# Two expert MLP stages of a four-layer transformer: first product with the weights stationary, copied per tile by VectorE

### Which function is being tuned?

```python
# third layer: x_flat is 2048 x 128, 8 experts, 2 per token, HIDDEN = 512
shared = silu(x_flat @ shared_w1.T) @ shared_w2.T
gate_logits = x_flat @ gate_w.T
top_k_gates, top_k_idx = jax.lax.top_k(gate_logits, 2)
top_k_gates = jax.nn.softmax(top_k_gates, axis=1)
h = jnp.einsum('td,ehd->teh', x_flat, experts_w1)
expert_out = jnp.einsum('teh,edh->ted', jax.nn.silu(h), experts_w2)
y = shared + (expert_out weighted by the gates)

# fourth layer: 7 routed experts, 1 per token, and a shared one; H = 256
z = x_MD @ w1_D2H                 # 128 -> 512
a, bgate = jnp.split(z, 2, axis=-1)
h = jax.nn.silu(bgate) * a        # 256 wide
y = y + g * (h @ w2_HD)
```

### What was edited?

The first product is computed turned: each 128 x 128 piece of the expert's first weights is the stationary operand and the turned rows are the moving one, so that the result has the hidden units on its partitions. `turn_h` and VectorE's copy behind it are gone; ScalarE (third layer) or VectorE's multiply (fourth) writes `hidT` straight from PSUM. VectorE reads the expert's number and copies its 128 x 512 weights into one of two fixed places (`w1_tile`), one tile ahead. `second` runs one tile behind `first`, with two banks for its result, and ScalarE copies the next tile's turned rows ahead of the Silu.

```diff
--- before.py
+++ after.py
@@ -309,7 +309,7 @@
 
 
 
-        hid = [RH[:, i * 512:(i + 1) * 512] for i in range(2)]
+        w1_tile = [RH[:, i * 512:(i + 1) * 512] for i in range(2)]
         gate = [RH[:, 1024 + i * 384:1024 + (i + 1) * 384] for i in range(2)]
         hidT = [RH[:, 1792 + i * 512:1792 + (i + 1) * 512].rearrange("p (j t) -> p j t", j=4) for i in range(2)]
 
@@ -390,8 +390,9 @@
                                                              "sh_psum sh_gated sh_ready so_psum shared_done".split())
 
         mT_psum, mT_ready = sem("mT_psum"), sem("mT_ready")
-        m1_psum, g_ready, h_ready = sem("m1_psum"), sem("g_ready"), sem("h_ready")
-        hT_psum, hT_ready, m2_psum, m2_done = sem("hT_psum"), sem("hT_ready"), sem("m2_psum"), sem("m2_done")
+        w1_ready = sem("w1_ready")
+        m1_psum, g_ready = sem("m1_psum"), sem("g_ready")
+        hT_ready, m2_psum, m2_done = sem("hT_ready"), sem("m2_psum"), sem("m2_done")
         nat_loaded = [sem(f"nat_loaded{i}") for i in range(4)]
         written = sem("written")
 
@@ -1164,9 +1165,7 @@
 
             def pe_mlp(r):
                 w, nj = r.width, r.width // P
-                tr, out_b = TR_BANK, Y_BANK
-                h_bank = [[bank[0], bank[1]], [bank[2], bank[3]]]
-                t_bank = [bank[4], bank[5]]
+                tr, out_b = TR_BANK, [bank[4], bank[5]]
 
                 def turn(it, s):
                     i = 4 * it + s
@@ -1180,30 +1179,24 @@
                 def expert(it, s):
                     return pe.value_load(texp_i[0:1, ds(4 * it + s, 1)], min_val=0, max_val=E - 1)
 
-                def first(it, s, e):
+                def first(it, s):
                     i = 4 * it + s
                     pe.wait_ge(mT_ready, r.at + i + 1)
                     if not isinstance(it, int) or i >= 2:
 
-                        pe.wait_ge(h_ready, r.at + i - 1)
-                    mm(h_bank[s % 2][0][:, :], mxT[s % 2][:, :], r.w1[:, ds(e * 512, 512)], start=True, stop=True).then_inc(m1_psum, 1)
-
-                def turn_h(it, s):
-                    i = 4 * it + s
-                    pe.wait_ge(h_ready, r.at + i + 1)
-                    if not isinstance(it, int) or i >= 2:
                         pe.wait_ge(hT_ready, r.at + i - 1)
-                    for j in range(nj):
-                        last = tp(t_bank[s % 2][:, j * P:(j + 1) * P], hid[s % 2][:, j * P:(j + 1) * P], ident[:, :])
-                    last.then_inc(hT_psum, 1)
+                    pe.wait_ge(w1_ready, r.at + i + 1)
+                    for j in range(4):
+                        last = mm(bank[s % 2][:, j * P:(j + 1) * P], w1_tile[s % 2][:, j * P:(j + 1) * P], mxT[s % 2][:, :], start=True, stop=True)
+                    last.then_inc(m1_psum, 1)
 
                 def second(it, s, e):
                     i = 4 * it + s
                     pe.wait_ge(hT_ready, r.at + i + 1)
-                    if not isinstance(it, int) or i > 0:
-                        pe.wait_ge(m2_done, r.at + i)
+                    if not isinstance(it, int) or i >= 2:
+                        pe.wait_ge(m2_done, r.at + i - 1)
                     for j in range(nj):
-                        last = mm(out_b[:, 0:D], hidT[s % 2][:, j, :], r.w2[:, ds(e * w + j * P, P)], start=(j == 0), stop=(j == nj - 1))
+                        last = mm(out_b[s % 2][:, 0:D], hidT[s % 2][:, j, :], r.w2[:, ds(e * w + j * P, P)], start=(j == 0), stop=(j == nj - 1))
                     last.then_inc(m2_psum, 1)
 
 
@@ -1219,22 +1212,20 @@
                     read(0)
                     for s in range(4):
                         if runs(s):
-                            first(it, s, e[s])
-
-                        read(*((1, -2), (2, -1), (3,), ())[s])
+                            first(it, s)
+
+                        read(*((1, -1), (2,), (3,), ())[s])
                         if runs(s + 1):
                             turn(it, s + 1)
                         if runs(s - 1):
-                            turn_h(it, s - 1)
-                        if runs(s - 2):
-                            second(it, s - 2, e[s - 2])
+                            second(it, s - 1, e[s - 1])
                 whole = r.tiles // 4
                 turn(0, 0)
                 steps(0)
 
                 with pe.Fori(1, whole if r.tiles % 4 else whole - 1) as it:
                     steps(it)
-                for it in range(whole if r.tiles % 4 else whole - 1, (r.tiles + 1) // 4 + 1):
+                for it in range(whole if r.tiles % 4 else whole - 1, r.tiles // 4 + 1):
                     steps(it)
 
             def narrow_kv(L):
@@ -1615,20 +1605,20 @@
                     act.wait_ge(m1_psum, r.at + i + 1)
                     if r.gated:
                         if not isinstance(it, int) or it > 0:
-                            act.wait_ge(h_ready, r.at + i - 1)
-                        a(gate[s][:, 0:w], h_bank[s][0][:, w:2 * w], ACT.Silu).then_inc(g_ready, 1)
+                            act.wait_ge(hT_ready, r.at + i - 1)
+                        a(gate[s][:, 0:w], bank[s][:, w:2 * w], ACT.Silu).then_inc(g_ready, 1)
                     else:
                         if not isinstance(it, int) or it > 0:
-                            act.wait_ge(hT_psum, r.at + i - 1)
-                        a(hid[s][:, 0:w], h_bank[s][0][:, 0:w], ACT.Silu).then_inc(h_ready, 1)
+                            act.wait_ge(m2_psum, r.at + i - 1)
+                        a(hidT[s][:, 0:nj, :], bank[s][:, 0:w].rearrange("p (j t) -> p j t", j=nj), ACT.Silu).then_inc(hT_ready, 1)
                 act.preload_act_table(ACT.Silu)
 
                 def steps(it):
                     for s in range(2):
                         i = 2 * it + s
-                        bend(it, s)
                         if not isinstance(i, int) or i + 1 < r.tiles:
                             turned(*((it, 1) if s == 0 else (it + 1, 0)))
+                        bend(it, s)
                 turned(0, 0)
                 steps(0)
                 with act.Fori(1, r.tiles // 2 - 1) as it:
@@ -2086,42 +2076,45 @@
 
             def dve_mlp(r):
                 w, nj = r.width, r.width // P
-                h_bank = [[bank[0], bank[1]], [bank[2], bank[3]]]
-                t_bank = [bank[4], bank[5]]
+                out_b = [bank[4], bank[5]]
+
+                def fetch(it, s):
+
+                    i = 2 * it + s
+                    if not isinstance(it, int) or it > 0:
+                        dve.wait_ge(m1_psum, r.at + i - 1)
+                    e = dve.value_load(texp_i[0:1, ds(2 * it + s, 1)], min_val=0, max_val=E - 1)
+                    v.tensor_copy(w1_tile[s], r.w1[:, ds(e * 512, 512)]).then_inc(w1_ready, 1)
 
                 def multiply(it, s):
                     i = 2 * it + s
                     dve.wait_ge(g_ready, r.gates0 + i + 1)
                     if not isinstance(it, int) or it > 0:
-                        dve.wait_ge(hT_psum, r.at + i - 1)
-                    tt(hid[s][:, 0:w], h_bank[s][0][:, 0:w], gate[s][:, 0:w], ALU.mult).then_inc(h_ready, 1)
-
-                def turned(it, s):
-                    i = 2 * it + s
-                    dve.wait_ge(hT_psum, r.at + i + 1)
-                    if not isinstance(it, int) or it > 0:
                         dve.wait_ge(m2_psum, r.at + i - 1)
-                    v.tensor_copy(hidT[s][:, 0:nj, :], t_bank[s][:, 0:w].rearrange("p (j t) -> p j t", j=nj)).then_inc(hT_ready, 1)
+                    tt(hidT[s][:, 0:nj, :], bank[s][:, 0:w].rearrange("p (j t) -> p j t", j=nj),
+                       gate[s][:, 0:w].rearrange("p (j t) -> p j t", j=nj), ALU.mult).then_inc(hT_ready, 1)
 
                 def finish(it, s):
                     i = 2 * it + s
                     dve.wait_ge(m2_psum, r.at + i + 1)
                     if not isinstance(it, int) or it > 0:
                         dve.wait_ge(stored[s], r.stored0 + 16 * it)
-                    v.tensor_copy(row_out[s][:, :], Y_BANK[:, 0:D]).then_inc(m2_done, 1)
+                    v.tensor_copy(row_out[s][:, :], out_b[s][:, 0:D]).then_inc(m2_done, 1)
 
                 def steps(it):
                     for s in range(2):
                         i = 2 * it + s
-                        if not isinstance(i, int) or 1 <= i <= r.tiles:
-                            turned(*((it - 1, 1) if s == 0 else (it, 0)))
+                        if not isinstance(i, int) or i + 1 < r.tiles:
+                            fetch(*((it, 1) if s == 0 else (it + 1, 0)))
                         if r.gated and (not isinstance(i, int) or i < r.tiles):
                             multiply(it, s)
-                        if not isinstance(i, int) or 2 <= i <= r.tiles + 1:
-                            finish(it - 1, s)
+                        if not isinstance(i, int) or 1 <= i <= r.tiles:
+                            finish(*((it - 1, 1) if s == 0 else (it, 0)))
+                fetch(0, 0)
                 steps(0)
```

(3 more changed lines are left out.)

### Where does the old version spend its time?

The page is one execution under the profiler, slowest core; times in us unless marked ns, Lnnn a source line. Parts: engine busy times, 40 slices in busy tenths (PEclk is TensorE's granted clock), DMA queues, the critical chain, the costliest instruction groups (busy, mean ns, idle before and its releaser), DMA issues.

```text
span 1174.3 us, 16913 instructions
## 1 busy us (share of the span) xinstructions
PE 927.2 (79%) x5265; PEld 670.0 (57%) x5266; DVE 567.4 (48%) x1683; ACT 467.2 (40%) x1024; POOL 348.9 (30%) x441
## 2 busy tenths in 40 slices
PE   5989998898995678867789936949894788966870
PEld 4546676653584566654578825726663577844440
DVE  2236566600013676765677734013334788664331
ACT  4755544474633343333256614312331345521220
POOL 5012233073024554240023210731224443005125
PEclk8999999898997798998889976969997689979895
DMA  7634542116544142220000004311111100001112
GB/s 240 208 106 148 175 141 65 37 48 243 220 141 112 40 105 75 75 70 1 1 1 2 1 20 152 134 45 49 45 48 39 26 14 10 1 1 43 47 43 74
DMA packets 90270, 89.39 MB, mean 76 GB/s; under 512 B 10168, under 2 KB 77500, under 8 KB 87740
## 3 DMA queue, kind: packets, MB, share of 16 engines
q1 hardware_dynamic: 76675, 45.94, 13.4%
q0 software_dynamic: 9104, 21.25, 5.9%
q10 hardware_dynamic: 4424, 21.34, 4.8%
HBM read 50.01 MB, written 37.22 MB: 74 GB/s over the span
## 4 chain that ended last, share of the span: by engine, by line
PE 60%; DVE 13%; POOL 7%; ACT 6%; issue 6%; DMA 4%; ACTq 2%; SPq 1%; POOLq 0%; DVEq 0%
PE psum L892 6%; PE psum L905 6%; PE psum L1189 6%; PE psum L1050 5%; PE psum L965 5%; PE psum L921 4%; POOL rows L769 4%; PE psum L1206 4%; PE psum L1037 3%; PE psum L942 2%; PE psum L1197 2%; PE psum L1332 2%; POOL got L789 2%; PE psum L1025 2%; ACTq L1724 2%
## 5 line engine op out<-in xcount | busy, mean ns | idle before, releaser
L700 POOL TENSOR_TENSOR PN<-RA,rs_w 128x616 f32<-128x616 f32 x64 | 80.1, 1254 | 208.6 <-DVE rs_w L1877 208.3
L1406 ACT ACTIVATE RH<-psum 128x384 f32<-128x384 f32 (+6 forms) x236 | 103.1, 478 | 94.3 <-PE psum L1037 43.6
L769 POOL DMA_INDIRECT rows<-XN,to_row x80 | 77.0, 962 | 128.0 <-DVE texp L2042 104.6
L2104 DVE COPY RH<-psum 128x512 f32<-128x512 f32 (+1 forms) x62 | 37.0, 597 | 110.3 <-PE psum L1197 110.2
L921 PE MATMUL psum<-R,xnT 128*128 128x308 f32 x256 | 83.1, 464 | 8.5 <-DVE RA L1870 5.9
L892 PE MATMUL psum<-RH,CT 97*128 97x512 f32 (+1 forms) x160 | 83.0, 650 | 7.3 <-ACT RH L1406 3.5
L1050 PE MATMUL psum<-RH,R 128*72 128x128 f32 x640 | 84.4, 282 | 0.0
L1876 DVE TENSOR_REDUCE rs<-RA 128x8 f32<-128x616 f32 x64 | 50.4, 787 | 66.6 <-ACT RA L1467 66.6
L1406 ACT ACTIVATE R<-psum 128x385 f32<-128x385 f32 (+2 forms) x114 | 59.6, 528 | 49.1 <-issue 19.7
L796 POOL DMA_DIRECT2D outs<-row_out x62 | 33.6, 541 | 148.1 <-DVE row_out L2111 148.1
L1050 PEld LDWEIGHTS psum<-RH,R 128*72 128x72 f32 x640 | 77.0, 151 | 0.0
(11 more groups left out here) (275 smaller groups left out, 1846.2 us busy)
## 6 DMA issues: line engine op xcount, KB each, us to landing
RP<-u SPq DMA_DIRECT2D x32, 576.0 KB, 4.2
u<-RV ACTq DMA_DIRECT2D x10, 1024.0 KB, 4.2
u<-RM ACTq DMA_DIRECT2D x8, 1024.0 KB, 4.9
RW<-in_L_ffn_w_dram SPq DMA_DIRECT2D x16, 256.0 KB, 3.0
R<-in_L_ffn_experts_w_dram SPq DMA_DIRECT2D x16, 256.0 KB, 3.1
outs<-row_out POOLq DMA_DIRECT2D x62, 64.0 KB, 1.8
rows<-zero_tile POOLq DMA_DIRECT2D x1, 2560.0 KB, 20.9
R<-in_L_ffn_Wl_ND2H_dram SPq DMA_DIRECT2D x1, 2048.0 KB, 9.7
```

The costliest lines, as they stand in the source:

```text
L700: g.tensor_tensor(by_key, z, spread(rs, 2, NK), ALU.mult).then_inc(pn_ready, 1)
L769: g.indirect_dma_start(R.rows[:, :], bass.IndirectOffsetOnAxis(ap=to_row[k][:, t:t + 1], axis=0), XN[:, t * D:(t + 1) * D], None).then_inc ...
L1406: return a(o, i, ACT.Copy)
```

### How fast was the old version?

| | before |
|---|---|
| median of 3 runs | 1167.65 us |
| lowest and highest run | 1161.4 and 1173.79 us |
| the profiled execution, its own time | 1176.05 us |
| its span in the trace | 1174.3 us |
| mean granted TensorE clock | 0.889 |
| PE busy / DVE busy / ACT busy / POOL busy | 79% / 48% / 40% / 30% |
| third layer's expert tiles | about 778 to 892 us |
| fourth layer's expert tiles | about 1087 to 1143 us |

### What happened to the run time?

| | before | after |
|---|---|---|
| median | 1170.72 us | 1140.01 us |
| lowest and highest run | 1161.4 and 1176.74 | 1139.55 and 1141.12 |
| span of the profiled execution | 1174.3 us | 1139.5 us |
| first tile's first product, third layer | 778.45 us | 770.72 us |
| third layer's stage | 116.3 us | 97.0 us |

The account below looks back on a forecast made before the run. TensorE was taken to set the pace in both expert stages. From 1167.65 us, 22 (third layer), 8 (fourth) and 1 (shorter pipelines) came off, giving about 1137 us; the forecast was 1138 us, range 1129 to 1151.

Parts of the forecast that it names:

- 22 us for the third layer: Third layer's expert stage: 0.55 us of each 2.74 us round goes, over 40 tiles.
- 8 for the fourth: Fourth layer's expert stage: some 0.35 us a tile goes over 22 tiles, from turning passes, first product and multiply wait.
- 1 for the shorter pipelines: Both expert stages: the pipelines are one tile shorter, which saves 1 us.
- TensorE sets the pace.: Both expert stages: TensorE begins a tile every 2.7 us between 798 and 875 us and hardly waits for another engine.
- The gaps behind issue I leave as they are.: TensorE's round, third layer: the idle gaps of 0.64 and 0.22 us marked "issue" stay unchanged.
- turn_h takes 0.45 us of the round, and goes.: TensorE's round, third layer: dropping the passes that turn the hidden tile saves their full 0.45 us.
- the 0.55 us a tile: Third layer's round of 2.74 us: the saving expected from dropping `turn_h` and from narrower passes in `first`.
- Eight narrow passes take 0.1 us less than two wide ones.: `first` on TensorE: eight 128 wide passes replace two 512 wide ones of 1.02 to 1.12 us, saving 0.1 us.
- VectorE's new copy takes no more than the old one.: VectorE, per tile: the weight copy from SBUF takes no more than the dropped copy's 0.69 us, plus an unpriced register read.
- In the third layer VectorE has ample room.: Third layer's stage: VectorE can take the weight copy and register read with ample room in the round.
- the prediction expected a wait there: Fourth layer: VectorE's 1.4 us and the read fill a 2.0 us round; a wait may take back a few us.
- The way to slower: Late weight copy makes TensorE wait, its clock falls, over 0.3 us more a tile, ending near 1187 us; slower's chance 0.03.

### Why was the prediction right in its sum, and where its steps were not?

**The cause.** The change made the kernel faster, from 1170.7 to 1140.0 us. In the third layer two causes of about equal size stand behind it: TensorE's instruction queue had one read of an expert's number less in every loop of four tiles, and the passes that turned the hidden tile back were gone. With the kernel before and one such read left out, four tiles of the third layer took 10.26 us in place of 10.97, and four of the fourth 8.9 in place of 9.65. (That edit also took four instructions that make addresses out of the loop of the third layer and two out of the fourth's, where the queue had 0.94 and about 0.5 us to spare.) With the changed kernel and the turning passes put back as dead work, four tiles of the third layer took 10.10 us in place of 9.35, and four of the fourth 8.87, as without them. The two parts make 0.71 + 0.75 = 1.46 of the 1.62 us that a loop of the third layer gained, and 0.75 + 0 of the 0.8 us of the fourth. So in the fourth layer nearly all of the gain in the loops is the read, and the turns that the change is about gave nothing. Of the 25.8 us that the two stages gained, the read has 9.6 us and the passes 9.1. The remaining 7 us are the 0.16 us of a loop that is left over and the shorter start and end of each stage (the first four rounds of the third layer took 9.9 us in place of 12.4); no run took those apart. The shares hold for one order, the read taken out first and the passes last. As the passes cover part of the queue's work, another order could share the gain out otherwise: neither the kernel before without its turning passes nor the changed kernel with a sixth read was run.

**The sum.** The prediction said 1138 us, from 22 us for the third layer, 8 for the fourth and 1 for the shorter pipelines. The stages, their starts and ends included, gave 19.3 and 6.5 us, 25.8 of those 31. That the medians differ by 30.7 us all the same is luck: the stages do not account for the last 5 us, and in the two profiled executions 9.0 us of the difference lay in unchanged code.

**"TensorE sets the pace."** True, but not by its passes alone. Of 10.97 us for four tiles the passes explain 4 x 2.30 = 9.2; the rest is the engine running dry while its queue works through register reads, a branch and waits. The changed kernel with a single read ahead of the tiles took 8.27 us for four tiles instead of 9.35; there five reads and the 16 instructions that make addresses had left the loop.

**"The gaps behind issue I leave as they are."** This is the step that failed, together with the next. The holes are the queue's work, and they move with what the change does to it. One read less made the longest of them shrink (from the start of the first product to the next pass 1.01 us, where it was 1.77), and the diff shows a read less (`(1, -2), (2, -1), (3,)` became `(1, -1), (2,), (3,)`). The passes that went had covered part of that work and laid it bare. As the two nearly cancel, the engine lost 1.75 us in four tiles before and as much after, and the term that was put at nothing came out in its total, by luck.

**"turn_h takes 0.45 us of the round, and goes."** These are the passes that turned the hidden tile back. The size was right: put back, they took 0.43 us from start to start. The gain was not: 0.75 us in four tiles, 0.19 a tile. While the engine makes those passes its queue gets ahead with the next reads; without them the queue's work shows as idle time. What was counted as 18 us in the third layer (0.45 x 40) was 8.8. Of the 0.55 us a tile that the prediction took off, 0.41 came: 0.19 from the passes, 0.18 from the read that it did not count, 0.04 left over. The shorter start and end gave about 3 us more, where it had counted 1 for both layers. In the fourth layer it counted 0.25 us a tile for the passes, and they gave nothing; nor did the waits of TensorE for VectorE get less there, 2.5 us for the multiply in 17 tiles before, 2.1 for the weights and 1.4 for the multiply after.

**"Eight narrow passes take 0.1 us less than two wide ones."** This is about the first product in four pieces of 128 columns. Wrong. The wide form took 0.86 us from start to start where nothing delayed what followed, the narrow form 0.89 to 0.90. The prediction had set the busy time of one (1.02 to 1.12 us, whose end is modelled) against the start-to-start time of the other. The kernel before with its first product in four pieces was slower by 1.1% (0.7 to 1.5), and its loops of four tiles 0.9 and about 1.4 us longer: the passes explain up to 0.16 us of that, and the queue had 82 instructions in a loop of the third layer in place of 69, nearly all of them for addresses from registers. In the changed kernel the pieces come free of this because their addresses are fixed: that is what the copy into fixed places buys.

**"VectorE's new copy takes no more than the old one."** Right: 0.43 to 0.47 us against 0.69. The Trainium skill, in "VectorE: DVE Perf Modes", section "What auto-detection actually checks", states that an operation with a single source goes at two elements a cycle when source and destination are both in SBUF and their outermost dimensions even or equal. The traces agree in direction: the same 512 elements a partition took 0.22 to 0.26 us less out of SBUF than out of PSUM. How much of that is the rate no run took apart.

**"In the third layer VectorE has ample room."** Wrong by a little. VectorE was busy for a third of the stretch, but its weight copy stands behind the last result's copy and behind its own branch and register read, 0.57 to 0.91 us in which it does nothing. In two rounds of four the copy ended only at 841.36 and 843.61 us, and TensorE's queue, ready 0.4 to 0.5 us before, went on at 841.40 and 843.64. The engine still had work then and shows no wait; the lost lead comes out as idle time, mostly where the loop closes (0.37 us there, and 0.05 without the copy). Without copy and wait a loop of the third layer took 8.73 us in place of 9.35 and its stage 5.2 us less; with the copy made twice the stage took 3.6 us more. In the fourth layer the prediction expected a wait there, and the two runs gave 1.4 us less and 4.0 us more.

**The way to slower** (the copy comes late in each round and the clock falls) did not come about: TensorE stood idle for the weights 0.2 us in the whole stage of the third layer and 2.5 us in that of the fourth, and the granted clock from 790 to 860 us and from 1066 to 1102 us stayed at 1.00, the level of 2.4 GHz.

### What carries over to other kernels?

When the timeline of an engine shows holes marked "issue", count the instructions of its queue in the loop (reads into registers, addresses from registers, waits, branches) and price each by the distance to the next one, not by its own record; a change that drops or adds one can be worth as much as the passes that it is about. Engine work taken from a loop whose queue is near its limit gives back less than its length, here 0.75 of 1.7 us in one stage and nothing in the other. Where a queue waits for another engine while the engine that it feeds still has work, no idle time shows at that place; look for the wait instruction's start in the queue. Compare passes by their distance from start to start, and compare stages, not whole runs, when unchanged code varies by as much as the effect.

### What did the runs show of the hardware?

- A read of a number from SBUF into a register of TensorE's queue has a record of 0.30 us and costs 0.70 to 0.75 us: the trace has 0.70 us from its start to the next instruction's that is not part of it, and one read less made a loop 0.71 to 0.75 us shorter. The Trainium skill, in "Perfetto Trace Analysis", section "Sequencer-only Instruction (DRAIN, etc)", says of instructions that only the sequencer handles that the profiler reports their execution, while fetch, decode and semaphore wait lie outside. The trace agrees that records leave time out: the three records of a read, 0.31, 0.15 and 0.02 us, cover 0.48 of the 0.70 us.
- An address taken from a register costs a queue instruction of 0.05 us per product, and these follow each other at 0.12 to 0.15 us. Four in place of one per tile, in the loop that was at its queue's limit for part of the time, made four tiles 0.9 us longer, of which the passes explain up to 0.16.
- With an equal number of columns, two float32 passes of 512 columns and eight of 128 with a weight load each took the same time within 0.04 us (0.86 and 0.90): the weight loads (0.19 us each in the records) lay behind the passes.
- The same unchanged code between the two stages took 190.6 to 198.2 us in eight traces; the granted clock was 0.82 or 0.83 where it took 190.6 to 192.1 us, and 0.79 where it took 195.6 to 198.2. What set the clock there was not tested.
